# Recurrent scan with whole-array matmuls and x products in six parts; linear attention with the key mask in its values

## The diff under test

In the scan the keys and values of two batches are projected at once in even steps by one product with all 128 columns of the context tile as weights. ACT copies the keys of both (even steps) and the values of one batch (each step) into tiles of 128 partitions; each slot of `values` holds only its own batch's 64 rows and zeros elsewhere, so the matrix is formed by a product over all 128 rows. A new semaphore frees the context tile. The x products of a group are cut into six pieces of 256 columns, issued behind the context part of the first six steps of the group before. In the linear attention the keys are no longer multiplied by the mask: the values are multiplied by it twice, and the columns behind them, which were ones, are written with the mask for each tile. The operation `mask_keys`, the last of a round, is gone, and `featd` is signalled by the values.

```diff
--- before.py
+++ after.py
@@ -783,13 +783,13 @@
         fc, ig = st.sb("fc", [P, S]), st.sb("ig", [P, S])
         wkv, wo3, heads = st.sb("wkv", [P, 2 * D]), st.sb("wo3", [P, D]), st.sb("heads", [P, D])
         cT = st.sb("cT", [P, 2, P])
-        kv = st.sb("kv", [S, 2, 2 * D])
+        keys, values = st.sb("keys", [P, 2, D]), st.sb("values", [P, 2, D])
         mT = st.sb("mT", [P, 2, D])
         gb = st.sb("gb", [P, 2, 8, D])
         psKG, psM = st.ps("psKG", [P, 512]), st.ps("psM", [P, 512])
         cload, g_stored = ([st.sem(f"{n}{k}") for k in range(2)] for n in ("cload", "g_stored"))
-        kg_done, kg_free, m_prod, m_done, g_free = (
-            st.sem(n) for n in ("kg_done", "kg_free", "m_prod", "m_done", "g_free"))
+        kv_done, kg_done, kg_free, m_prod, m_done, g_free = (
+            st.sem(n) for n in ("kv_done", "kg_done", "kg_free", "m_prod", "m_done", "g_free"))
         ps = [[st.ps(f"ps{k}_{q}", [P, 512]) for q in range(3)] for k in range(2)]
         loaded, start, cstep, gact, part, xpart, hstep, freed, zero = (
             st.sem(n) for n in ("loaded", "start", "cstep", "gact", "part", "xpart", "hstep", "freed", "zero"))
@@ -806,7 +806,7 @@
                 sp.dma_start(wo3[:], A["l3_woT"]).then_inc(loaded, 16)
 
                 def load_c(i, s, j):
-                    sp.wait_ge(kg_done, i * 2 - 2 + DONE)
+                    sp.wait_ge(kv_done, i + 1)
                     sp.dma_start(cT[:, s, :], A["ctxT"][:, ds(i * P, P)]).then_inc(cload[s], 16)
                 two_slots(sp, NT, load_c)
 
@@ -828,13 +828,13 @@
 
             @block.vector
             def _(dve):
-                for b in (c, kv, mT):
+                for b in (c, keys, values, mT):
                     dve.memset(b[:], 0.0).then_inc(zero, 1)
                 dve.tensor_scalar(heads[:], R.bd8[:].rearrange("p a b -> p (a b)"), C2 ** -0.5, None,
                                   ALU.mult).then_inc(zero, 1)
                 dve.sem_inc(m_done, 1)
                 dve.wait_ge(loaded, 112)
-                dve.wait_ge(zero, 4)
+                dve.wait_ge(zero, 5)
                 dve.tensor_scalar(c[:, 0, :], c[:, 0, :], cin[:, 0:1], None, ALU.add).then_inc(cstep, 1)
 
                 def body(t, s, j):
@@ -857,29 +857,32 @@
             @block.tensor
             def _(pe):
                 pe.wait_ge(loaded, 112)
-                pe.wait_ge(zero, 4)
+                pe.wait_ge(zero, 5)
                 pe.sem_inc(kg_done, DONE)
                 pe.sem_inc(m_prod, 1)
 
-                def context_part(t, k, keys=True, matrix=True):
+                pe.sem_inc(kv_done, 2)
+
+                def context_part(t, k, project=True, matrix=True):
                     pe.wait_ge(kg_free, t + 1)
+                    if project and k % 2 == 0:
+                        pe.matmul(psKG[:, 0:2 * D], cT[:, k // 2 % 2, :], wkv[:], start=True,
+                                  stop=True).then_inc(kv_done, 1)
                     pe.wait_ge(m_done, t + 1)
-                    if keys:
-                        pe.matmul(psKG[0:S, 0:2 * D], cT[:, k // 2 % 2, k % 2 * S:k % 2 * S + S], wkv[:],
-                                  start=True, stop=True)
                     pe.matmul(psKG[:, 2 * D:3 * D], mT[:, k % 2, :], wo3[:], start=True, stop=True).then_inc(kg_done, 1)
                     if matrix:
-                        last = kv[:, (k + 1) % 2, :]
-                        pe.matmul(psM[:, 0:D], last[:, D:], last[:, 0:D], start=True, stop=True).then_inc(m_prod, 1)
-
-                def xparts(n, s, j):
-                    pe.wait_ge(gact, n * 24 + 24)
-
-                    for q in range(3):
-                        x = pe.matmul(ps[s][q][:], wx[:, q, :], R.XT[:, ds(n * 512, 512)],
-                                      start=True, stop=False, skip_group_check=True)
-
-                def steps(n, s, j):
+                        pe.matmul(psM[:, 0:D], values[:, (k - 1) % 2, :], keys[:, (k - 1) // 2 % 2, :], start=True,
+                                  stop=True).then_inc(m_prod, 1)
+
+                def xpart(n, s, piece):
+                    if piece == 0:
+                        pe.wait_ge(gact, n * 24 + 24)
+                    q, half = piece % 3, piece // 3
+                    cols = slice(256 * half, 256 * half + 256)
+                    pe.matmul(ps[s][q][:, cols], wx[:, q, :], R.XT[:, ds(n * 512 + 256 * half, 256)],
+                              start=(half == 0), stop=False, skip_group_check=True)
+
+                def steps(n, s, more=True):
                     for k in range(8):
                         t = n * 8 + k
                         pe.wait_ge(cstep, t + 1)
@@ -889,16 +892,24 @@
                         if k % 2 == 0:
                             pe.wait_ge(cload[k // 2 % 2], (n * 2 + k // 4) * 16 + 16)
                         context_part(t, k)
-
-                skewed(pe, NB, xparts, steps)
-                context_part(B, 0, keys=False)
-                context_part(B + 1, 1, keys=False, matrix=False)
+                        if more and k < 6:
+                            xpart(n + 1, 1 - s, k)
+
+                for piece in range(6):
+                    xpart(0, 0, piece)
+                with pe.Fori(0, NB // 2 - 1) as j:
+                    steps(2 * j, 0)
+                    steps(2 * j + 1, 1)
+                steps(NB - 2, 0)
+                steps(NB - 1, 1, more=False)
+                context_part(B, 0, project=False)
+                context_part(B + 1, 1, project=False, matrix=False)
 
             @block.scalar
             def _(act):
                 act.sem_inc(gact, 48)
                 act.sem_inc(kg_free, 1)
-                act.wait_ge(zero, 4)
+                act.wait_ge(zero, 5)
 
                 def steps(n, s, j):
                     for k in range(8):
@@ -911,7 +922,10 @@
                             act.wait_ge(g_free, free_at(n))
                         act.wait_ge(kg_done, t + 1 + DONE)
                         act.wait_ge(m_prod, t + 1)
-                        act.activation(kv[:, k % 2, :], psKG[0:S, 0:2 * D], ACT.Copy)
+                        if k % 2 == 0:
+                            act.activation(keys[:, k // 2 % 2, :], psKG[:, 0:D], ACT.Copy)
+                        rows = slice(64 * (k % 2), 64 * (k % 2) + 64)
+                        act.activation(values[rows, k % 2, :], psKG[rows, D:2 * D], ACT.Copy)
                         act.activation(gb[:, s, k, :], psKG[:, 2 * D:3 * D], ACT.Copy).then_inc(kg_free, 1)
                 two_slots(act, NB, steps)
                 act.wait_ge(g_free, free_at(NB))
@@ -1577,9 +1591,9 @@
         spread = st.sb("spread", [P, 2, C2, 2, H2, 4])
         psK = st.ps("psK", [P, 2, 512])
         psT, psA, psO = ([st.ps(f"{n}{k}", [P, 512]) for k in range(2)] for n in ("psT", "psA", "psO"))
-        names = ("wload", "ready", "n3d", "scaled", "shifted", "featd", "chain", "kvd", "kvmd", "qt", "qm", "attd",
+        names = ("wload", "ready", "n3d", "scaled", "shifted", "featd", "kvd", "kvmd", "qt", "qm", "attd",
                  "dchain", "spreadd", "outd", "outm")
-        (wload, ready, n3d, scaled, shifted, featd, chain, kvd, kvmd, qt, qm, attd, dchain, spreadd, outd,
+        (wload, ready, n3d, scaled, shifted, featd, kvd, kvmd, qt, qm, attd, dchain, spreadd, outd,
          outm) = (st.sem(n) for n in names)
         with nc.Block() as block:
             @block.sync
@@ -1660,21 +1674,16 @@
                 dve.sem_inc(kvmd, 1)
                 dve.tensor_copy(mask[:, 0:D], R.bd8[:].rearrange("p a b -> p (a b)")).then_inc(ready, 1)
                 dve.tensor_copy(mask[:, D:W], R.bd8[:, :, 0]).then_inc(ready, 1)
-                for s in range(2):
-                    dve.memset(va[:, s, D:W], 1.0).then_inc(ready, 1)
-                dve.wait_ge(ready, 4)
+                dve.wait_ge(ready, 2)
                 dve.wait_ge(wload, 80)
 
                 def features(i, s, j):
                     dve.wait_ge(shifted, i + 1)
                     dve.wait_ge(kvd, free_at(i))
                     dve.wait_ge(qt, free_at(i))
-                    dve.tensor_scalar(feat[:, s, :, :], n3[:, s, 0:2, :], 0.0, EK, ALU.max, ALU.add).then_inc(chain, 1)
-                    dve.tensor_scalar(va[:, s, 0:D], n3[:, s, 2, :], em[:, ds(i, 1)], None, ALU.mult)
-
-                def mask_keys(i, s, j):
-                    dve.wait_ge(chain, i + 1)
-                    dve.tensor_scalar(feat[:, s, 1, :], feat[:, s, 1, :], em[:, ds(i, 1)], None,
+                    dve.tensor_scalar(feat[:, s, :, :], n3[:, s, 0:2, :], 0.0, EK, ALU.max, ALU.add)
+                    dve.tensor_scalar(va[:, s, D:W], R.ones[:, 0:H2], em[:, ds(i, 1)], None, ALU.mult)
+                    dve.tensor_scalar(va[:, s, 0:D], n3[:, s, 2, :], em[:, ds(i, 1)], em[:, ds(i, 1)], ALU.mult,
                                       ALU.mult).then_inc(featd, 1)
 
                 def heads_only(i, s, j):
@@ -1718,7 +1727,7 @@
```

(2 more changed lines are left out.)

## The computation

```python
# layer 0, feed forward: x is (128, 64, 128), scanned over its first axis
def step(c, xt):
    ft = sigmoid(xt @ wf.T + c @ uf.T + bf)
    it = sigmoid(xt @ wi.T + c @ ui.T + bi)
    gt = tanh(xt @ wc.T + c @ uc.T + bc)
    return ft * c + it * gt, None
c_final, _ = lax.scan(step, c0, x)

# layer 3, attention on ctx: no softmax, so (q k^T) v = q (k^T v), per batch and head
k, v = key @ Wk.T, value @ Wv.T
out = einsum('bhqk,bkhd->bqhd', einsum('bqhd,bkhd->bhqk', q, k) / sqrt(8), v) @ Wo.T

# layer 2, linear attention: 16 heads of depth 8, em is the mask by position
q_prime = relu(qh) + 1e-6
k_prime = (relu(kh) + 1e-6) * em
vh = vh * em
kv = einsum('bhnd,bhne->bhde', k_prime, vh)
z = 1 / (einsum('bhnd,bhd->bhn', q_prime, k_prime.sum(axis=-2)) + 1e-6)
att = einsum('bhnd,bhde,bhn->bhne', q_prime, kv, z)
```

## Baseline

| | us |
|---|---|
| median of three runs | 3345.68 |
| the profiled execution, time | 3345.06 |
| the profiled execution, span | 3343.5 |
| gate products of the state (L887), first to last start | 633.2 to 951.8 |
| from the first feature operation (L1672) to the last key mask (L1677) | 2112.7 to 2346.7 |
| key mask (L1677), 64 times: least, median, most | 0.265, 1.060, 1.071 |

### Profiler output for the unedited kernel

One profiled execution on the slowest core, in us unless ns is written; L12 is line 12 of the kernel. 1 busy time (PEld: TensorE's weight loads), 2 busy tenths in 40 slices (PEclk: granted clock), 3 DMA queues, 4 the chain that ended last, 5 costly groups with the idle time before them and its releaser, 6 DMA issues. The chain is left out here.

```text
span 3343.5 us, 68605 instructions
## 1 busy us (share of the span) xinstructions
PE 2565.7 (77%) x18052; PEld 1972.0 (59%) x18053; DVE 2213.7 (66%) x5747; ACT 1431.4 (43%) x3292; POOL 911.6 (27%) x1039
## 2 busy tenths in 40 slices
PE   5777770799986999999998675688349926569993
PEld 5423330466655888888887225466249823469993
DVE  4569989533343666666666898899855576645574
ACT  1433331355534888888884004344313342124441
POOL 4036663000008600000000000455036230077526
PEclk9999995799997999999996898799659967589997
DMA  3343430011105644444341001000003213133323
GB/s 114 124 151 115 115 111 2 21 38 38 44 21 171 186 96 100 95 98 100 93 99 26 31 25 53 9 0 0 18 23 97 67 36 101 51 92 113 103 79 110
DMA packets 239763, 247.92 MB, mean 74 GB/s; under 512 B 37141, under 2 KB 174888, under 8 KB 237640
## 3 DMA queue, kind: packets, MB, share of 16 engines
q1 hardware_dynamic: 216570, 196.03, 21.3%
q0 software_dynamic: 23120, 51.05, 4.9%
HBM read 98.95 MB, written 72.48 MB: 51 GB/s over the span
## 5 line engine op out<-in xcount | busy, mean ns | idle before, releaser
L395 PE MATMUL norm_ps<-ident,norm_xh 128*128 128x128 f32 x256 | 69.3, 428 | 223.2 <-DVE norm_xh L366 216.9
L596 POOL TENSOR_TENSOR mlstm_kbd<-mlstm_kT,bd16q 128x512 f32<-128x512 f32 x128 | 132.2, 1054 | 233.3 <-DMA mlstm_kT<-in_ctxT 213.0
L395 PEld LDWEIGHTS norm_ps<-ident,norm_xh 128*128 128x128 f32 x256 | 51.1, 237 | 234.7 <-issue 216.5
L1348 POOL IOTA route_rev<- 128x8 int32 x1 | 0.1, 144 | 686.5 <-SPq L1345 686.5
L1617 POOL TENSOR_TENSOR linear_n<-linear_n,linear_gm 128x384 f32<-128x384 f32 x64 | 63.8, 996 | 376.6 <-DMA linear_em<-in_l_mask 275.7
L2117 PE MATMUL experts_psY<-proj,experts_hT 128*128 x1248 | 164.9, 275 | 0.0
L2183 DVE COPY experts_hT<-experts_psT 128x512 f32<-128x512 f32 x156 | 107.9, 692 | 84.6 <-PE experts_psT L2109 84.6
L1651 PE MATMUL linear_psO<-linear_dw,linear_spread 128*128 128x128 f32 x1024 | 132.5, 283 | 35.4 <-DVE linear_spread L1705 35.4
L2117 PEld LDWEIGHTS experts_psY<-proj,experts_hT 128*128 128x128 f32 x1248 | 151.7, 192 | 0.2 <-issue 0.2
L1446 DVE SCALAR_TENSOR_TENSOR X<-experts_ps,wt,X 128x128 f32 x512 | 137.9, 344 | 19.6 <-PE experts_ps L1430 12.1
L1651 PEld LDWEIGHTS linear_psO<-linear_dw,linear_spread 128*128 128x128 f32 x1024 | 120.9, 194 | 46.7 <-issue 44.2
(11 more groups left out here) (408 smaller groups left out, 8038.5 us busy)
## 6 DMA issues: line engine op xcount, KB each, us to landing
attend_vv<-attend_vraw SPq DMA_DIRECT2D x512, 128.0 KB
khop<-hop_kh SPq DMA_DIRECT2D x16, 1024.0 KB
mlstm_kh<-khop SPq DMA_DIRECT2D x64, 256.0 KB
slots<-attend_nil POOLq DMA_DIRECT2D x232, 64.0 KB, 2.4
experts_xt<-slots SPq DMA_DIRECT2D x232, 64.0 KB
outs<-experts_y SPq DMA_DIRECT2D x232, 64.0 KB
mlstm_vv<-in_ctx SPq DMA_DIRECT2D x128, 64.0 KB
G<-scan_gb POOLq DMA_DIRECT2D x16, 512.0 KB
```

The source lines that it names most:

```text
L395: t = pe.transpose(ps[s][:, k * P:(k + 1) * P], place(g, s, k), R.ident[:])
L596: m = gp.tensor_tensor(kbd[:, s, b, :, :], bcast_mid(kT[:, s, b * S:b * S + S], H0), bcast_in(R.bd16q[:], S), ALU.mult)
```

## Measured

Faster: a run takes 3.2% less time than it did.

The kernel after takes 3236.7 us (median of four runs, 3231.55 to 3239.0), the kernel before 3345.66 us in the same series: a ratio of 0.9675, 95% interval 0.9662 to 0.9687, or 109 us less. The profiled execution has a span of 3234.8 us against 3343.5 us.

A forecast was written before the change was run, and what follows sets the result against it. The prediction took PE's queue to bound the scan and the key masking behind POOL's shift to set the linear attention's round: 3345.7 - 62 - 32 = 3252 us, predicted as 3254 us, range 3232 to 3300 us.

The forecast's parts named there:

- PE's queue was full, and narrow products made it so: Scan: PE's queue sets the 2.22 us step, the recurrence alone needs about 1.8; products changing the array's shape expose weight loads.
- these two products: Scan, the two small products after keys and values: 0.83 us of every step, estimated 0.5 us with whole-array products.
- Fewer projections: Scan: the projection of keys and values, 0.58 us of every step, falls to about 0.45 us in every second step.
- The x products in six parts: Scan: x products stay the same work but are spread over six steps; PE needs about 2.1 us with a piece.
- The scan's size: Scan: the change takes off about 62 us over 128 steps.
- the averaging: Scan: PE at about 1.7, 1.25 or 2.1 us against a 1.8 us recurrence averages near 2.0 instead of 2.5 us.
- the key mask (an operation of DVE) met POOL's shift and waited for it: Linear attention: masking keys takes 1.07 us, starting just after POOL's shift and ending with it; it sets the 3.75 us round.
- The linear attention's size: Linear attention: without the key masking, PE's work binds next, about 32 us less.
- the difference of the rounds: Linear attention: rounds of 3.75 us for each of 64 tiles, then bound by PE's 3.1 us a tile; about 32 us less.
- The fear that features and values would lock to POOL: Linear attention: features and values wait for POOL mid-round, rounds of 4.0 to 4.4 us, 15 to 40 us lost; 30%.

## Looking back

### Why the prediction was right, and where it missed

Forecast was a fall from 3345.7 to 3254 us, 3232 to 3300 us; measured were 3236.7 us. The direction and the mechanisms held, two sizes were too small, and one loss was not foreseen. That the time lies inside the range is partly luck: the two gains were 21 us larger than forecast, and without the 8.5 us lost elsewhere the kernel would have taken 3228 us, below the range. The range also left out what the forecast itself gave 30%: 15 to 40 us lost in the linear attention would have meant 3299 to 3324 us.

- **Main cause, the scan (76.6 of the 109 us): PE's queue was full, and narrow products made it so.** Right. Before, a step took 2.22 us, while the new state was ready 0.46 us before PE took it up. With whole-array products and the x products left whole, the steps fell to 1.80 us, the time of the recurrence itself, and the scan from 318.6 to 259.9 us. With the projection of keys and values run in every step as well, so as often as before but on the whole array, the scan took 262.5 us. So 56 of the 77 us come from the array's shape. The product behind the 64-column projection, and the one with 64 rows behind that, each began only with its own weight load, and PE needed 0.42 us from each start to the next; with all 128 rows and columns it was 0.22 us. The forecast gave these two products 0.5 us together, they took 0.44.
- **Fewer projections.** With the x products whole, half as many projections are worth 3 us (262.5 - 259.9). With the x products in pieces they are worth more, as PE has hardly any slack there: a step with the gate products (0.61), a projection (0.49), the two small products (0.22 each) and a piece (0.44) fills 1.98 us of PE, by the starts in the trace after. Six such steps would be 11.9 us, where the three pairs of steps now take 11.3. Over 15 groups that is an estimate of 9 us; no run shows it.
- **The x products in six parts.** Right that they fill what the recurrence leaves free, and that they need the rest of the change: alone they gave nothing (3344.9 us, ratio 1.0004, steps of 2.65 instead of 2.22 us), on top of whole-array products and half as many projections 17.7 us.
- **The scan's size.** Forecast 62 us, measured 76.6 us. The step that failed was the averaging. The forecast had steps of 2.1 us with a projection and an x piece and 1.8 us otherwise. Three of the first and five of the second make 1.91 us a step; it was rounded to "near 2.0". Measured were 242.0 / 127 = 1.906 us, but that this meets 1.91 is luck. A long step is partly made up by the next, 2.09 and 1.69 us, which gives 1.87 us over a group, and loads of ACT's function table, told below, bring it back up.
- **The linear attention: the key mask (an operation of DVE) met POOL's shift and waited for it.** Right. In the traced round before, the mask ended at 2243.41, ACT normalised from 2243.63, POOL scaled from 2244.97 and shifted from 2246.05, 2.64 us after the mask's end. DVE's other operations, which followed each other without a gap, took 2.66 us. So the next mask was issued at 2246.07, just behind the shift, and ended with it. As the mask's own end set the time of the next shift, this repeated: the ring through three engines locked itself to 3.72 us from the ninth round on; the four rounds ahead of it took 2.9 to 3.1 us. A timeline of the kernel before:

```profile
2243.63 1.26 ACT L1600 ACTIVATE linear_n<-qkv,nbias,rstd 128x128 f32 x3 [1.46 <-DVE linear_feat L1677]
...
2244.97 1.00 POOL L1617 TENSOR_TENSOR linear_n<-linear_n,linear_gm 128x384 f32<-128x384 f32 x1 [1.65 <-ACT linear_n L1600]
...
2246.05 1.00 POOL L1619 TENSOR_TENSOR linear_n<-linear_n,linear_bt 128x384 f32<-128x384 f32 x1
2246.07 1.06 DVE L1677 TENSOR_SCALAR linear_feat<-linear_feat,linear_em 128x128 f32<-128x128 f32 x1
```

  With the mask kept but moved out of POOL's way the loop took 195.4 us instead of 234.2, what the change reached (195.3). With the mask left last but written as a tensor_tensor, the rounds in which it got ahead of POOL took 3.0 us and the others 3.7 us. The operation saved was worth nothing; its place was. The Trainium skill, page "GPSIMD Engine Reference", section "Specifications", says that POOL shares its SBUF interfaces with VectorE, with contention from instructions in a two-port mode or with two SBUF inputs. The traces agree for a tensor_tensor of two SBUF tiles, which waited (1.07 us for 0.27). A tensor_scalar waited too (1.06 us for 0.275); no trace here shows the mode it ran in.
- **The linear attention's size.** Forecast 32 us, measured 38.9 us. The step that failed is the difference of the rounds: 3.75 - 3.1 us over 64 tiles is 41 us by the forecast's own figures, and it took 32 without a reason. The 3.1 us that it read from PE's work are met only on average (195.3 / 63 = 3.10): the first four rounds together take 17 us, before and after alike, and the others 3.01 us each. The measured gain is the 0.71 us between 3.72 and 3.01 in each of the 55 rounds in which the mask waited.
- **The fear that features and values would lock to POOL** (30%, rounds of 4.0 to 4.4 us) did not come true. ACT no longer starts at DVE's signal: it waits for PE to turn the queries (1.42 us), copies them and then normalises, and so POOL stands still for 0.89 us just when DVE's three operations come. A small collision is left: in every third round another operation of DVE, the product of the reciprocals with their mask, waits for the end of the shift, 0.46 to 0.52 us for 0.27, and that round takes 3.13 us instead of 2.96.
- **Not foreseen: 8.5 us lost in the last stage**, which the change does not touch: 335.7 us before, 344.2 us after, from the first to the last product of the experts' outputs, at a granted clock of 1.00 in both (2.4 GHz). The loss is at every fourth tile: 36 of 39 took 2.42 to 2.58 us after, and 33 of 39 took 2.17 to 2.28 us before; the others took about 2.14 in both. It came with the scan's part alone (345.1 us) and with whole x products and a projection in every step (342.9), and not with whole x products and half as many projections (335.5), with the x products in pieces and nothing else (336), with the mask moved (335.5) or made a tensor_tensor (334.5). Busy time in 60 us from the middle of that stage, first before, then after, shows the same PE at 100% with fewer products (the columns are window, its length, then busy time and count of PE, PEld, DVE, ACT and POOL, granted clock, DMA share, GB/s):

```profile
3110.00:3170.00 60.00, 60.00 (x449) 54.84 (x448) 35.55 (x84) 24.36 (x56) 37.87 (x40) 1.00 0.38 105
```

```profile
2993.00:3053.00 60.00, 60.00 (x434) 53.74 (x435) 34.51 (x82) 23.76 (x55) 37.97 (x40) 1.00 0.37 103
```

  Every fourth tile is where the unrolled loop turns; what makes that turn dearer was not tried and is open.

### What to carry to other kernels

When PE's queue sets a step, look for products that use half of the array between products that use all of it, and give them all 128 rows and columns, even with zeros or with twice the work: here at least 0.4 us of each step lay in loads that did not hide. Cutting work into pieces to fill gaps pays only once there are gaps. Where an operation's median is four times its minimum, look for an operation of another engine that ends just before it does, and try moving it before removing it.

### What the runs showed of the hardware

- A weight load hides behind a running product where both use all 128 rows and columns: the load behind the projection started at 757.08, 0.21 us before its product. Behind a product with 64 columns the load started with its own product, after 0.39 us idle. The Trainium skill, page "TensorE: Matmul & The Clock Gate", section "The mechanism", says that loads overlap with products in flight only where the row groups differ. Here they overlapped between products on all row groups, so the measurement decides against that "only". The Trainium skill, page "TensorE: Matmul & The Clock Gate", section "Step-by-step: what each phase is for", names a second case, a load to a background buffer, which would allow it. Why the narrow product keeps the load back is not settled by these runs.
- Where DVE and POOL collide, one waits for the whole instruction of the other: POOL's shift grew from 1.00 to 1.15 us when a 0.27 us operation of DVE was ahead of it, and DVE's grew to 1.07 us in the other order. Operations that read PSUM were not held: the spread took 0.68 us beside POOL. The reciprocal, which reads only SBUF, was not held either (at most 0.25 us, inside the shift). Which goes first depends on the time of issue and on the operation: the tensor_tensor went first at 0.02 us behind POOL's recorded start and waited at 0.08 us, and the tensor_scalar waited already at 0.02 us.
- In the unrolled loop of two groups, ACT loads its function table once each time round. Before, that fell into the 2.6 us in which PE made x products, and all 15 steps across a group's end took the same 4.9 us; now it lies on the recurrence. A timeline of ACT in the kernel after:

```profile
752.71 1.28 ACT L919 ACT_TABLE_LOAD   x1
...
754.00 0.72 ACT L919 ACTIVATE scan_gates<-scan_ps,scan_bias 128x64 f32<-128x64 f32 x3
...
755.77 0.76 ACT L919 ACTIVATE scan_gates<-scan_ps,scan_bias 128x64 f32<-128x64 f32 x3 [0.58 <-PE scan_ps L890]
```

  The gates before it start at 751.34, these at 754.00: 2.66 us instead of 1.80. Part of that is made up: by PE's starts this step and the next take 2.62 and 1.81 us, where the same two steps of a group without a load take 2.08 and 1.70. That is 0.65 us, seven times, at most 4.5 us that the change could still gain.
